# A projection's portion ahead of the transposes in TensorE's loop: group norm and attention on 8 cores

## Chip, cores and metric

One Trainium2 chip, 8 cores; each core runs the same program on 2 of the 16 images. The metric is the device time of the slowest core in microseconds. Engines: TensorE (PE; its weight loads are shown as PEld), VectorE (DVE), ScalarE (ACT), GpSimd (POOL) and SyncE (SP), which issues most DMAs.

## What is computed

The reference, cut to what matters (x is 16 x 512 x 32 x 32 f32, so c = 512 channels and t = 1024 positions an image; 8 heads of 64 channels; 32 groups):

```
xn = group_norm(x) * gn_w + gn_b
qkv = einsum('oc,bct->bot', qkv_w, xn) + qkv_b
q, k, v = split(qkv.reshape(b * 8, 192, t), 3, axis=1)
weight = softmax(einsum('bct,bcs->bts', q * scale, k * scale))
a = einsum('bts,bcs->bct', weight, v)
out = x + einsum('oc,bct->bot', proj_w, a) + proj_b
```

## The kernel before

Every operand of a matmul is held as two f16 parts, hi and lo, and a product is the sum of three matmuls (hi hi, hi lo, lo hi) in f32 in PSUM. The kernel is written with one instruction stream for each engine, each a fixed order, with semaphores between them.

After a head (statistics of image 0, its normalisation, turning and splitting the weights, the first projections) comes a loop of 128 steps, n = 64 b + i for image b. Step n carries several tiles of different age through the pipeline; a tile is 128 queries of one head against all 1024 keys:

- **scores** (L540, matmuls on L536) of tile n + 1, second half, and of tile n + 2, first half: six matmuls 64x512 that use one half of the array's rows each, the two heads of a pair side by side. They need the exponentials of tile n - 1 (`e_done`), which free their banks. VectorE then takes the row maximum (L1009 to L1018; L1025 for tiles whose two banks do not lie side by side).
- ScalarE writes the exponentials, the numerators, to `Pr` (L707) and their f16 hi part for the first 768 keys (L718); GpSimd writes the lo part (L1180), and SyncE has both turned by a DMA (L436). Those of the last 256 keys are turned by TensorE.
- **transposes** (L557, on L563): two f32 transposes 128x128 of tile n - 1 into the bank TO. They wait for the exponentials (`e_done`), for VectorE having read the tile before from TO (`tl_done`), and for the outputs' read where those shared the bank (`at_read`). Behind them ScalarE writes the hi part (L724), then VectorE the lo part (L1030).
- **filler** (L483, on L504): the portion of a projection that this step does. A projection ("item") is 12 matmuls 128x512 into the one bank FB: q and k of a pair of heads (qk), v of 128 positions (v), or the last projection (proj). `portion` (L139) splits each over 2 to 4 steps by the tables `LOOP_FILLERS` (L93), so 6, 4 or 3 matmuls a step; every step of the loop has one. Before the first portion of an item TensorE waits for `y_done`: that VectorE has scaled the item before out of FB (L1002, L1006 or L994). Items of proj also wait for `at_done`.
- **weighted_sum** (L566, on L586): 24 matmuls of tile n - 4 with v into the bank AV. It needs the turned numerators, and for each fourth tile that VectorE has divided the former sums out of AV (L1038, `on_done`).
- In steps with n % 4 == 1 from 9 on, **outputs_transposed** (L590, on L596) turns the outputs of four tiles, directly behind the scores; ScalarE reads them (L731) once the transposes of the step are done too. These are called output steps here.

VectorE's order in step n: in each fourth step the division (L1036, L1038); for image 1 the statistics in the steps of `STAT_STEPS`; row maximum of tile n + 1; lo part of the turned tile n - 1 (L1030); if an item was finished in step n, its scaling; in the steps of `NORM_STEPS` (25, 27, 29, 30, 32, 34, 35, 37) a normalised part of image 1 (L983); the first half of a row maximum. ScalarE's order: exponentials of tile n, hi part, outputs' read, hi part of the turned tile n - 1 (L724), hi part of the item finished in step n - 1 (L773), hi part of the normalised (L744). Exponentials of tile n write the buffer of tile n - 2, so they wait for the transposes and the lo part of that tile.

The finishes by the tables, step numbers from 41 on: 41, 43, 46 (v); 49, 51, 54, 56 (qk); 58, 60, 63 (v); 66, 69, 72, 75, 78, 81, 84, 86, 89, 92, 95, 97 (qk); 100, 102, 105, 108, 111, 113, 116, 119, 122, 125 and 127 (proj). Before: 2, 5, 9, 12, 16, 20, 23, 26, 28, 31, 33 (qk), 36, 38 (v).

```
634  n = b * STEPS + i
636      scores(n + 1)
638      outputs_transposed(n // 4 - 2)
640      transposes(n - 1)
646      pe.wait_ge(y_done, NUMBER[item])
650      filler(item, lo, hi)
657      weighted_sum(n - LAG)
```

Of the kernel before, what the change touches and what calls it, by code (L numbers as in the profile page):

```python
# [138 lines left out]
def portion(b, i):  # L139

    for item, start, length in LOOP_FILLERS[b]:
        if start <= i < start + length:
            edge = [12 * k // length for k in range(length + 1)]
            return item, edge[i - start], edge[i - start + 1]
    return None, 0, 0
# [45 lines left out]
def bass_groupnorm_attention_kernel(nc, x, gn_w, gn_b, qkv_w, qkv_b, proj_w, proj_b, out):  # L191
# [15 lines left out]
    with ExitStack() as ctx:  # L207
# [151 lines left out]
        def wait(eng, s, value):  # L359

            if value > 0:
                eng.wait_ge(s, value)
# [43 lines left out]
        def _(sp):  # L406
# [10 lines left out]
            def load_residual(k):  # L417

                _, b, n, m = PROJ_ORDER[k]
                wait(sp, stored[k % SLOTS], k // SLOTS * 16)  # L420
                sp.dma_start(xres[:, k % SLOTS, :], xr_v[b, m * P:(m + 1) * P, n * HALF:(n + 1) * HALF]) \
                    .then_inc(res_loaded[k % SLOTS], 16)

            def store(item):

                _, b, n, m = item
                k = PROJ_ORDER.index(item)
                sp.wait_ge(y_done, NUMBER[item] + 1)
                sp.dma_start(out_v[b, m * P:(m + 1) * P, n * HALF:(n + 1) * HALF], xres[:, k % SLOTS, :]) \
                    .then_inc(stored[k % SLOTS], 16)  # L430
# [38 lines left out]
        def _(pe):  # L469
            def w_turned(item, bank):  # L470

                m = item[2]
                if m < 12:
                    pe.wait_ge(w_loaded[m // 4], 32)
                    src = wn[:, wn_at(m)]
                else:
                    pe.wait_ge(wp_loaded, 16)
                    src = wpn[:, m - 12]
                for kc in range(KC):
                    ins = nc.tensor.transpose(bank[:, kc * P:(kc + 1) * P], src[:, kc * P:(kc + 1) * P], id32[:])  # L480
                ins.then_inc(filler_psum, 1)

            def filler(item, first=0, last=12, bank=FB[:], signal=True):  # L483

                kind, b, i0, i1 = item
                if kind == "w":
                    w_turned(item, bank)
                    return
                for n in range(first, last):
                    kc, ps, pm = FILLER_MATMULS[n]  # L490
                    if n % 3 == 0 and item in (("v", 0, 0, 0), ("v", 1, 0, 0), ("v", 1, 4, 0), ("qk", 1, 0, 0)):

                        pe.wait_ge(xn_done[kc], 1 if b == 0 else 2 if item == ("v", 1, 0, 0) else 3)
                    if kind == "qk":
                        m = (i1 // 2) * 4 + i0
                        lhsT = Wqkv[:, ps, kc, m * P:(m + 1) * P]
                        rhs = XN[:, b, pm, kc, (i1 % 2) * HALF:(i1 % 2 + 1) * HALF]
                    elif kind == "v":
                        lhsT = XN[:, b, ps, kc, i0 * P:(i0 + 1) * P]
                        rhs = Wqkv[:, pm, kc, 2 * C:3 * C]  # L500
                    else:
                        lhsT = Wp[:, ps, kc, i1 * P:(i1 + 1) * P]
                        rhs = OUTS[b][:, pm, kc, i0 * HALF:(i0 + 1) * HALF]
                    ins = nc.tensor.matmul(bank, lhsT, rhs, start=(n == 0), stop=(n == 11))  # L504
                if last == 12:
                    ins.then_inc(filler_psum, 1)

            def group_average(X, stage):

                pe.wait_ge(stat_in, X * 2 + stage + 1)  # L510
                nc.tensor.matmul(MEANS, gavg[:], spread2[:] if stage else moments[:, :, 0], start=True, stop=True) \
                    .then_inc(stat_out, 1)
# [27 lines left out]
            def scores(n):  # L540


                new = n + 1
                if new < IMAGES * STEPS and new % 4 == 0:

                    b, i = new // STEPS, new % STEPS
                    pe.wait_ge(filler_out, QKV_BEFORE[NUMBER["qk", b, tile_of(b, i)[0], 3]] + 1)

                wait(pe, e_done, n - 1)
                second = half_scores(n, 1) if n >= 0 else [None] * len(SCORE_PRODUCTS)  # L550
                first = half_scores(new, 0) if new < IMAGES * STEPS else [None] * len(SCORE_PRODUCTS)
                for last, other in zip(second, first):
                    pass
                if n >= 0:
                    (last if other is None else other).then_inc(s_done, 1)

            def transposes(n):  # L557

                pe.wait_ge(e_done, n + 1)
                wait(pe, tl_done, n)  # L560
                wait(pe, at_read, (n - 5) // 4)
                for c in range(ND, ST):
                    last = nc.tensor.transpose(TP[:, c - ND, :], Pr[:, n % 2, c * P:(c + 1) * P], id32[:])  # L563
                last.then_inc(t_done, 1)

            def weighted_sum(n):  # L566

                b, i = n // STEPS, n % STEPS
                pair, _, a = tile_of(b, i)
                h, count, k = 2 * pair + a, n // 4, n % 4  # L570
                if i == 0:

                    pe.wait_ge(filler_out, QKV_BEFORE[NUMBER["v", b, 7, 0]] + 1)
                    pe.wait_ge(ones_set, b + 1)
                if k == 0:

                    wait(pe, on_done, count)

                pe.wait_ge(tl_done, n + 1)
                pe.wait_ge(turned[n % NPT], 16 * (n // NPT + 1))  # L580
                for c in range(ST):
                    for pp, pv in PRODUCTS:
                        cols = D if pv == LO else D + 1
                        v = VL[:, b, c, h] if pv == LO else VH[:, b, c, h, 0:D + 1]
                        pt = PTD[:, n % NPT, pp, c, :] if c < ND else PTE[:, n % NPT, pp, c - ND, :]
                        last = nc.tensor.matmul(SUMS[:, k, 0:cols], pt, v,  # L586
                                                start=(c == 0 and pp == pv), stop=(c == ST - 1 and pp == LO))
                last.then_inc(av_tile, 1)

            def outputs_transposed(count):  # L590

                pe.wait_ge(on_done, count + 1)
                wait(pe, at_read, count)
                wait(pe, tl_done, min(4 * count + 8, IMAGES * STEPS))
                for j in range(2):
                    last = nc.tensor.transpose(OT[:, j * P:(j + 1) * P],  # L596
                                               on[:, 2 * j:2 * j + 2, :].rearrange("p a d -> p (a d)"), id32[:])
                last.then_inc(ot_done, 1)
# [33 lines left out]
            for b in range(IMAGES):  # L632
                for i in range(STEPS):
                    n = b * STEPS + i
                    if n + 1 < IMAGES * STEPS:
                        scores(n + 1)
                    if n % 4 == 1 and n >= 9:
                        outputs_transposed(n // 4 - 2)
                    if n >= 1:
                        transposes(n - 1)  # L640
                    item, lo, hi = portion(b, i)
                    if item:
                        if lo == 0:


                            pe.wait_ge(y_done, NUMBER[item])
                            if item[0] == "proj":

                                pe.wait_ge(at_done, 16 if item[1] == 0 else 16 + 12)
                        filler(item, lo, hi)  # L650
                    if b == 0 and i - 1 in (MEAN_STEP, VAR_STEP):

                        pe.wait_ge(stat_read, 3 if i - 1 == MEAN_STEP else 4)
                    if b == 0 and i in (MEAN_STEP, VAR_STEP):
                        group_average(1, (i == VAR_STEP) * 1)
                    if n >= LAG:
                        weighted_sum(n - LAG)
# [608 lines left out]
```

## Time and profile before

| | |
|---|---|
| time, median of 3 runs | 487.49 us (487.32 to 489.7) |
| the profiled execution, its own time | 486.33 us |
| its span, slowest core (7) | 484.6 us; all cores 479.8 to 484.6 |
| busy, share of the span | PE 429.3 us (89%), PEld 252.0 (52%), DVE 349.7 (72%), ACT 364.5 (75%), POOL 329.1 (68%) |
| granted TensorE clock | 0.98 to 0.99 on every core |
| loop | scores of the first steps at 79 us, last weighted sum at 469 us |
| chain that ended last, by engine | PE 57%, DVE 15%, ACT 8%, DMA 7%, issue 6%, POOL 4% |

How to read it: the profiled execution is one of its own, 1.16 us under the median. A busy share is an average over stages with different limits. Matmuls are pipelined: a matmul 128x512 is listed with 0.38 us, but they start 0.22 us apart, so start times tell more than durations. "Idle before, releaser" is the time for which the engine stood still and what ended it; "issue" stands where the profile shows no releaser.

### The profile page before, as it was taken

The numbers are of one execution on the slowest core, as the hardware profiler recorded it, in microseconds if no ns is written. First come the engines' busy times: TensorE is split into PE (matmuls) and PEld (weight loads), VectorE is DVE, ScalarE is ACT, GpSimd is POOL, SyncE is SP. The second block draws the span as 40 slices with busy tenths as digits, with TensorE's granted clock in tenths as the row PEclk, the third lists the DMA queues.
The fourth block names the chain that finished last, engine by engine and source line by source line (L and its number), as shares of the span: only waits on it lengthen the run. The fifth ranks groups of instructions, "written<-read, shape, count | busy, mean of one in ns | idle before, by whom it ended". The sixth has DMA issues, their size and how long they took to land.

```text
span 484.6 us, 12779 instructions; the slowest of 8 cores (479.8 to 484.6 us)
## 1 busy us (share of the span) xinstructions
PE 429.3 (89%) x5010; PEld 252.0 (52%) x5010; DVE 349.7 (72%) x688; ACT 364.5 (75%) x543; POOL 329.1 (68%) x294
## 2 busy tenths in 40 slices
PE   0339999889899878799999999999999999998985
PEld 0213653355556444456556566666565665564652
DVE  0795646888887777778776788788777777777622
ACT  1282435989788877899998899999999888887800
POOL 1062336767689888788887788788887759576821
PEclk9978999999999999999999999999999999999999
DMA  8965000887768667598888887989988999999973
GB/s 212 224 179 167 1 1 0 143 147 138 132 133 128 113 99 122 97 142 139 147 111 153 122 141 134 161 133 146 132 150 137 140 155 207 207 215 169 222 191 120
DMA packets 208742, 67.94 MB, mean 140 GB/s; under 512 B 201504, under 2 KB 201516, under 8 KB 208684
## 3 DMA queue, kind: packets, MB, share of 16 engines
q1 hardware_dynamic: 208624, 67.13, 77.8%
q8 instruction: 40, 0.66, 0.7%
q14 instruction: 18, 0.15, 0.1%
q10 hardware_dynamic: 60, 0.01, 0.0%
HBM read 12.60 MB, written 4.19 MB: 35 GB/s over the span
## 4 chain that ended last, share of the span: by engine, by line
PE 57%; DVE 15%; ACT 8%; DMA 7%; issue 6%; POOL 4%; SPq 1%; ACTq 1%; POOLq 0%; DVEq 0%
PE FB L504 20%; PE AV L586 12%; PE SC L536 12%; PE TO L563 6%; ACT Pr L707 5%; DMA out_dram<-xres 3%; POOL PHL L1180 3%; PE TO L504 3%; DVE nmax L1017 2%; DMA vec_rows<-in_L_conv_proj_b_dram 2%; DVE xc L983 2%; DVE halves L927 2%; DMA xres<-in_x_dram 2%; ACT PTE L724 2%; PE TO L596 2%
## 5 line engine op out<-in xcount | busy, mean ns | idle before, releaser
L1180 POOL TENSOR_TENSOR PHL<-Pr,PHL 128x768 f16<-128x768 f32 x128 | 210.4, 1647 | 62.2 <-ACT PHL L718 61.3
L707 ACT ACTIVATE Pr<-SC,nbias,sscale 128x1024 f32<-128x1024 f32 (+1 forms) x154 | 160.3, 1058 | 32.7 <-DVE nbias L1018 29.5
L1017 DVE TENSOR_REDUCE nmax<-SC 128x1 f32<-128x1024 f32 x102 | 124.5, 1221 | 38.1 <-PE SC L536 36.4
L718 ACT ACTIVATE PHL<-Pr 128x768 f16<-128x768 f32 x128 | 107.9, 843 | 4.1
L536 PE MATMUL SC<-QK 64*128 64x512 f16 x768 | 105.6, 379 | 2.8 <-ACT Pr L707 2.7
L586 PEld LDWEIGHTS AV<-V,PTD 128*128 128x128 f16 x2304 | 86.8, 98 | 33.1 <-DVE on L1038 3.5
L586 PE MATMUL AV<-V,PTD 128*128 128x65 f16 (+1 forms) x2304 | 90.6, 193 | 3.4 <-DVE on L1038 2.6
L504 PE MATMUL FB<-XN,Wqkv 128*128 128x512 f16 x360 | 91.0, 379 | 1.0 <-DVE yf L1006 1.0
L1030 DVE TENSOR_TENSOR PTE<-TO,PTE 128x256 f16<-128x256 f32 x128 | 53.7, 419 | 32.2 <-ACT PTE L724 30.6
L563 PE MATMUL TO<-id,Pr 128*128 128x128 f32 x256 | 53.8, 292 | 8.7 <-DVE PTE L1030 4.3
L563 PEld LDWEIGHTS TO<-id,Pr 128*128 128x128 f32 x256 | 27.1, 141 | 50.1 <-issue 39.5
L724 ACT ACTIVATE PTE<-TO 128x256 f16<-128x256 f32 x128 | 47.3, 370 | 2.9 <-PE TO L563 2.9
L504 PEld LDWEIGHTS FB<-XN,Wqkv 128*128 128x128 f16 x360 | 34.4, 98 | 27.8 <-DVE yf L1006 2.9
L586 PE MATMUL AV<-V,PTE 128*128 128x65 f16 (+1 forms) x768 | 44.2, 193 | 0.0
L1175 POOL TENSOR_TENSOR QK<-yf,QK 128x512 f16<-128x512 f32 x32 | 37.8, 1181 | 9.0 <-ACT QK L773 9.0
L504 PE MATMUL FB<-Wqkv,XN 128*128 128x512 f16 x144 | 37.3, 398 | 5.9 <-DVE Wqkv L920 5.5
L536 PEld LDWEIGHTS SC<-QK 64*128 64x128 f16 x768 | 27.5, 94 | 27.4 <-ACT Pr L707 3.9
L1175 POOL TENSOR_TENSOR V<-yf,V 128x512 f16<-128x512 f32 x16 | 18.7, 1169 | 22.3 <-ACT V L773 22.3
L586 PEld LDWEIGHTS AV<-V,PTE 128*128 128x128 f16 x768 | 31.9, 98 | 0.0
L1018 DVE TENSOR_SCALAR nbias<-nmax,sscale 128x1 f32<-128x1 f32 x128 | 27.4, 214 | 4.5
L1186 POOL TENSOR_SCALAR xres<-xres,vecs 128x512 f32<-128x512 f32 x16 | 11.0, 693 | 25.6 <-DMA xres<-in_x_dram 25.6
L773 ACT ACTIVATE QK<-yf 128x512 f16<-128x512 f32 x32 | 20.0, 624 | 9.3 <-DVE yf L1006 9.3
(131 smaller groups left out, 427.9 us busy)
## 6 DMA issues: line engine op xcount, KB each, us to landing
xc<-in_x_dram SPq DMA_DIRECT2D x8, 512.0 KB, 4.9
xres<-in_x_dram SPq DMA_DIRECT2D x16, 256.0 KB, 3.5
out_dram<-xres SPq DMA_DIRECT2D x16, 256.0 KB, 3.7
QK<-in_L_conv_qkv_w_dram SPq DMA_DIRECT2D x6, 512.0 KB, 15.7
PTD<-PHL SPq DMA_TRANSPOSE x128, 3.9
PTD<-in_L_conv_proj_w_dram SPq DMA_DIRECT2D x1, 1024.0 KB, 20.4
vec_rows<-in_L_conv_qkv_b_dram ACTq DMA_DIRECT2D x3, 2.0 KB
vec_rows<-in_L_conv_gn_w_dram ACTq DMA_DIRECT2D x1, 2.0 KB
```

The lines of the kernel that those rows point to most:

```text
L504: ins = nc.tensor.matmul(bank, lhsT, rhs, start=(n == 0), stop=(n == 11))
L536: yield nc.tensor.matmul(SC[:, bank, :], QK[rows, slot, 0, pq, t * P:(t + 1) * P], QK[rows, slot, 1, pk, half * HALF:(half + 1) * HALF], s ...
L563: last = nc.tensor.transpose(TP[:, c - ND, :], Pr[:, n % 2, c * P:(c + 1) * P], id32[:])
L586: last = nc.tensor.matmul(SUMS[:, k, 0:cols], pt, v, start=(c == 0 and pp == pv), stop=(c == ST - 1 and pp == LO))
L707: ins = nc.scalar.activation(Pr[:, n % 2, cols], banks, ACT.Exp, bias=nbias[:, n % 4:n % 4 + 1], scale=sscale[:, 0:1])
L718: nc.scalar.activation(PHL[:, n % NPHL, HI], Pr[:, n % 2, 0:DC], ACT.Copy).then_inc(ph_done, 1)
L724: nc.scalar.activation(PTE[:, n % NPT, HI], TP, ACT.Copy).then_inc(th_done, 1)
L1017: chain(v.tensor_reduce(nmax[:, q:q + 1], scores_of(n)[0][1], AX.X, ALU.max, negate=True))
L1018: v.tensor_scalar(nbias[:, q:q + 1], nmax[:, q:q + 1], sscale[:, 0:1], LOG_PS, ALU.mult, ALU.add) \
L1030: v.tensor_tensor(PTE[:, n % NPT, LO], TP, PTE[:, n % NPT, HI], ALU.subtract) \
L1175: v.tensor_tensor(lo, y, hi, ALU.subtract).then_inc(filler_out, 1)
L1180: v.tensor_tensor(PHL[:, n % NPHL, LO], Pr[:, n % 2, 0:DC], PHL[:, n % NPHL, HI], ALU.subtract).then_inc(pl_done, 1)
```

## The change

In each step the portion of the projection, with its waits, is issued ahead of the transposes of tile n - 1. The scores, `outputs_transposed`, the group averages and the weighted sum keep their places, and no other engine's stream is touched.

```
--- before.py
+++ after.py
@@ -636,8 +636,6 @@
                         scores(n + 1)
                     if n % 4 == 1 and n >= 9:
                         outputs_transposed(n // 4 - 2)
-                    if n >= 1:
-                        transposes(n - 1)
                     item, lo, hi = portion(b, i)
                     if item:
                         if lo == 0:
@@ -648,6 +646,8 @@
 
                                 pe.wait_ge(at_done, 16 if item[1] == 0 else 16 + 12)
                         filler(item, lo, hi)
+                    if n >= 1:
+                        transposes(n - 1)
                     if b == 0 and i - 1 in (MEAN_STEP, VAR_STEP):
 
                         pe.wait_ge(stat_read, 3 if i - 1 == MEAN_STEP else 4)
```

## Rows read from the trace of the kernel before

**Rows 1.** Two stretches: us, busy time (x instructions) of each engine, clock, DMA share, GB/s

```profile
83.00:205.00 122.00, 106.11 (x1320) 61.28 (x1318) 98.33 (x186) 102.10 (x152) 97.17 (x89) 1.00 0.72 124
...
205.00:455.00 250.00, 248.34 (x3208) 149.96 (x3207) 194.17 (x372) 224.08 (x324) 194.36 (x162) 1.00 0.94 154
```

**Rows 2.** Waits, 83 to 205 us: who waited for whom; us, times, longest

```profile
DVE PTE L1030 <- ACT PTE L724: 18.8, 21, 1.8
...
ACT XN L744 <- DVE xc L983: 10.6, 8, 2.2
...
PE TO L563 <- issue: 4.2, 7, 0.8
...
PE TO L563 <- DVE PTE L1030: 3.2, 6, 0.8
```

**Rows 3.** Timeline of step 54: start us, us, engine, line, operation

```profile
247.66 0.82 PE L536 MATMUL SC<-QK 64*128 64x512 f16 x6
...
248.41 0.44 PE L563 MATMUL TO<-id,Pr 128*128 128x128 f32 x2
...
248.69 1.03 PE L504 MATMUL FB<-XN,Wqkv 128*128 128x512 f16 x4
...
249.55 0.71 PE L586 MATMUL AV<-V,PTD 128*128 128x65 f16 x18
...
249.92 0.41 DVE L1030 TENSOR_TENSOR PTE<-TO,PTE 128x256 f16<-128x256 f32 x1
...
250.25 0.81 DVE L1006 TENSOR_SCALAR yf<-FB,result_scale,vecs 128x512 f32<-128x512 f32 x1
...
250.37 0.82 PE L536 MATMUL SC<-QK 64*128 64x512 f16 x6
```

**Rows 4.** Timeline of step 53, which turns outputs

```profile
244.73 0.82 PE L536 MATMUL SC<-QK 64*128 64x512 f16 x6
...
245.48 0.44 PE L596 MATMUL TO<-id,on 128*128 128x128 f32 x2
...
245.76 0.38 PE L563 MATMUL TO<-id,Pr 128*128 128x128 f32 x2
...
245.97 1.03 PE L504 MATMUL FB<-XN,Wqkv 128*128 128x512 f16 x4
...
246.38 0.46 ACT L731 ACTIVATE at<-TO,vecs 128x256 f32<-128x256 f32 x1
...
246.74 0.38 ACT L724 ACTIVATE PTE<-TO 128x256 f16<-128x256 f32 x1
...
247.10 1.21 ACT L707 ACTIVATE Pr<-SC,nbias,sscale 128x1024 f32<-128x1024 f32 x1
```

**Rows 5.** Timeline, 472 to 474 us: L596 directly behind projection matmuls

```profile
472.62 0.38 PE L596 MATMUL TO<-id,on 128*128 128x128 f32 x2
...
473.03 0.48 ACT L731 ACTIVATE at<-TO,vecs 128x256 f32<-128x256 f32 x1 [8.64 <-PE TO L596]
```

**Rows 6.** Timeline, TensorE, 80 us: projection directly behind scores

```profile
79.97 1.04 PE L504 MATMUL FB<-XN,Wqkv 128*128 128x512 f16 x4
```

**Rows 7.** Timeline of step 43, VectorE: scaling of a v projection

```profile
218.47 0.74 DVE L1002 TENSOR_SCALAR yf<-FB,result_scale 128x512 f32<-128x512 f32 x1
```

**Rows 8.** Timeline of steps 26 to 28, around the start of a projection

```profile
159.17 0.80 DVE L1006 TENSOR_SCALAR yf<-FB,result_scale,vecs 128x512 f32<-128x512 f32 x1
...
160.03 1.47 PE L504 MATMUL FB<-XN,Wqkv 128*128 128x512 f16 x6 [0.26 <-DVE yf L1006]
...
160.92 0.36 ACT L724 ACTIVATE PTE<-TO 128x256 f16<-128x256 f32 x1
...
161.32 0.42 DVE L1030 TENSOR_TENSOR PTE<-TO,PTE 128x256 f16<-128x256 f32 x1
...
161.66 1.56 DVE L983 TENSOR_SCALAR xc<-xc,slope,shift 128x512 f32<-128x512 f32 x1
...
163.26 0.63 ACT L744 ACTIVATE XN<-xc 128x512 f16<-128x512 f32 x1 [1.45 <-DVE xc L983]
```

More of the change, by code:

```diff
@@ L638, in _ @@
                         outputs_transposed(n // 4 - 2)
-                    if n >= 1:
-                        transposes(n - 1)
                     item, lo, hi = portion(b, i)
@@ L650, in _ @@
                         filler(item, lo, hi)
+                    if n >= 1:
+                        transposes(n - 1)
                     if b == 0 and i - 1 in (MEAN_STEP, VAR_STEP):
```

## Prediction

> **What bounds the kernel now.** I read the profile from the whole to the single step: busy time by stretch, who waited for whom, then the timeline of single steps. I number the loop's steps n = 0 to 127; a step begins with its scores.
>
> By stretches [rows 1], TensorE is busy 248.3 of 250 us between 205 and 455 us, where steps 40 to 125 lie. In the steps of the first image before that (83 to 205 us) it is busy 106.1 of 122, and ScalarE, VectorE and GpSimd are not full either. So the later stretch is bound by TensorE's own queue, with almost no wait in it, and the earlier one by waits that run round several engines. The waits of 83 to 205 us [rows 2] say which: VectorE waited 18.8 us for the hi part of the turned tile (L724), ScalarE 10.6 us for the normalised half (L983), and TensorE some 7.4 us ahead of its transposes (3.2 for L1030, 4.2 with no releaser named).
>
> One step of the later stretch [rows 3] (n = 54) starts at 247.66. From there: transposes at 0.75, four projection matmuls at 1.03, the weighted sum at 1.89, the next scores at 2.71. Everything follows without a gap. On VectorE the subtraction of the turned tile (L1030) starts at 2.26 and the scaling of the finished projection (L1006) at 2.59, which ends at 3.40, while the next step's projection, which needs that bank FB again, starts at 2.71 + 1.03 = 3.74. This margin of 0.3 us is what the change works on.
>
> **The change part by part.** Moved is one portion (3, 4 or 6 pairs of weight load and matmul of L504, with its waits for `y_done` and `at_done`) ahead of two transposes (L563), in TensorE's queue alone. No instruction is added or removed, no DMA is moved, and the queues of SP and GpSimd keep their order. The scores, the turning of the outputs (L596) and the weighted sum keep their places. Three things follow.
>
> *1. The seam behind the scores.* The pair of transposes takes 1.03 - 0.75 = 0.28 us behind the scores, 0.21 behind other full-array matmuls (L563 at 245.76 to the projection at 245.97 [rows 4]), since its first weight load is then hidden; its busy time is 0.38 instead of 0.44, and also 0.38 directly behind projection matmuls [rows 5]. A projection directly behind scores, as in the first pass, takes 1.04 instead of 1.03 us for four matmuls [rows 6]. So a step gains 0.28 - 0.21 - 0.01, about 0.05 us. In a step that turns outputs, L596 stays directly behind the scores and nothing is gained. Of the steps 40 to 126, 65 are without L596: 65 x 0.05 = 3.3 us gained. The bounds are 0 and 0.07 a step (the whole of 0.28 - 0.21); I take 0.05, which the rows give. The Trainium skill's page "TensorE: Matmul & The Clock Gate", section "LDWEIGHTS (loading the stationary operand)", lets a weight load depend on its columns alone; both loads have 128, so by it the swap of what stands behind the scores would gain nothing and my total would be 3.3 us higher. The rows differ from that: directly behind the scores the f32 pair is longer by 0.06 us (0.44 against 0.38 busy), the four f16 matmuls by 0.01.
>
> *2. The bank FB, at the step after a finished projection.* VectorE takes its work in order: row maximum, the turned tile's lo part (L1030), then the scaling of FB. L1030 needs L724 on ScalarE, which needs the transposes, and these now come behind the projection. From a step's start: projection at 0.75, transposes 0.86 + 0.01 later at 1.62, ScalarE able to start L724 0.41 after them (L596 at 472.62 to L731 at 473.03 [rows 5]) at 2.03, L1030 0.40 later (160.92 to 161.32 [rows 8]) at 2.43, the scaling 0.33 after that [rows 3] at 2.76. It takes 0.80 (qk) or 0.74 (v and proj, [rows 7]), and FB is free for TensorE 0.06 after its end (159.97 to 160.03 [rows 8]): at 3.62 or 3.56. The next projection wants it at 0.75 + 0.87 + 0.21 + 0.82 + 0.75 = 3.40. TensorE therefore waits 0.22 or 0.16 us. Portions of six shift both sides by the same 0.43.
>
> If the finishing step turns outputs, L596 takes 0.28, so the transposes start at 1.90, and ScalarE reads the outputs first (L731, 0.36 from start to start [rows 4]): 1.90 + 0.41 + 0.36 + 0.40 + 0.33 + 0.86 = 4.26, or 4.20. The next projection wants FB at 2.93 + 0.75 = 3.68. Wait: 0.58 or 0.52. If the next step is the one that turns outputs, its projection wants FB at 2.66 + 1.03 = 3.69, past 3.62, and nothing waits.
>
> By the filler tables, the finishes in steps 41 to 125 are 32: 15 plain (7 qk, 8 v or proj), 9 in an output step (5 qk, 4 others), 8 just ahead of one. Cost: 7 x 0.22 + 8 x 0.16 = 2.8, and 5 x 0.58 + 4 x 0.52 = 5.0, together 7.8 us. What VectorE then does later (row maximum by up to 0.4) is covered by ScalarE's and the scores' lag of two steps, over 1 us.
>
> *3. The first image, steps 1 to 39.* Here TensorE waits anyway. (a) In the first step of a projection both the transposes and FB waited, side by side; in step 27 FB came free for 160.03 only [rows 8], and the transposes had run before. Now they run behind it, 0.21 us that is no longer covered, in about 11 such steps: +2.3. The seam gains 0.05 in some 26 others: -1.3. (b) In the eight steps that normalise image 1 a single ring holds: L724 (160.92), L1030 (161.32), the normalised half (161.66), its hi part on ScalarE (163.26), the next exponentials behind it at 163.8 [rows 8]. With the transposes behind six matmuls from 160.03, L724 can start at 160.03 + 1.30 + 0.41 = 161.74, not 160.92: 0.8 us later, all of it in the ring. The same sum for the first steps 29, 32, 34 and 37 gives 0.3, 0.3, 0.4 and 0.4 past what already held L1030. Together +2.2. (c) Where a later portion stands first, it covers a wait of the transposes: at most the 7.4 us of [rows 2]; but the next wait (FB, outputs, exponentials) takes over in most of them. I take 0.9, in steps 2 to 8. Sum of 3: +2.3 - 1.3 + 2.2 - 0.9 = +2.3.
>
> At the end, the outputs' sums wait for VectorE behind the last turned tile; 0.25 us later, before a wait for a DMA: +0.2.
>
> **Sum:** -3.3 + 7.8 + 2.3 + 0.2 = **+7.0 us**. The profiled execution took 486.33 us (span 484.6), 1.16 under the median of 487.49, so it becomes 493.3; set on the median, 494.5. Under 0.5%, 2.4 us, is about what a measurement of this kernel can't tell from no change.
>
> **Rivals.**
> *A. Cover wins; not slower.* The portion ahead of the transposes covers their whole wait in the first image, 7.4 us, because TensorE's own chain, not the ring through VectorE, sets the time there. Place: steps 2 to 39. With the seam's 3.3, against 7.8 at FB: -2.9 us, 484.6. It decides from the point where more than 4.5 of the 7.4 us survive the next wait. For it: the waits are real. Against: VectorE's 18.8 and ScalarE's 10.6 us in the same stretch show TensorE waiting with them.
> *B. ScalarE becomes the bound.* It is busy 224 of 250 us [rows 1], and in output steps its next exponentials (L707) would start 0.66 us late (1.90 + 0.41 + 0.36 + 0.36 = 3.03 against 2.37 [rows 4]). If that went through to the scores in all 22 such steps: +14.5, total 509. Against: exponentials started at 3.0 end at 4.3 (1.21 us [rows 4]), and the scores that need them start two steps on, at 5.6.
> *C. Each boundary costs nothing* because FB's scaling is not behind L1030 in effect: only the other terms are left, -0.8 us, 486.7. It needs a margin 0.22 larger than computed; VectorE's order is fixed, so I give it little.
>
> **How the numbers follow.** The sum as worked out: 0.72. A: 0.10. B: 0.08. C: 0.05. A mixture in which the first image costs far more (the ring's delays adding to one another): 0.05, about 500. The range: its low end takes the seam at 0.07 (-4.6), FB at 7.8, the first image at -2 (with 5.2 for (c)), about +1.4, so 489; its high end takes the seam at 0 and the first image at three times its size, 7.8 + 6.9 + 0.2 = 15, so 502.5. A, C and most of B are outside of it. Slower by over 0.5% has my sum, B and the mixture: 0.85. A and C are split between within 0.5% (0.10) and faster (0.05).
>
> **What would show it.** Transposes at 1.62 of a step, pairs of 0.38 busy instead of 0.44; weighted sums at 1.83; plain steps of 2.66. A wait of TensorE at FB for L1006, L1002 and L994 of some 8 us between 205 and 465, about 0.2 in plain and 0.5 to 0.6 behind output steps, where [rows 1] leave room for 2 at most. L1030 waiting for L724 in each step. In steps 27 to 37 later exponentials. Wrong: FB's wait under 3 us, plain steps still of 2.71, or waits of the scores for L707.

## The result and the profile after

The changed kernel takes 499.63 us in the median of 4 runs (495.52 to 501.61), beside 488.60 for 4 runs of the kernel before: ratio 1.0229, 95% interval 1.0185 to 1.0273, so 9 to 13 us slower. Forecast were 7.0 us more and a range of 489.0 to 502.5. The profiled execution took 498.56 us. Some executions of every kernel run in a slower state, in which the cores of one die or of both have a lower granted clock and take some per cent longer; the times and ratios here leave these out.

From the page of the kernel after (slowest core, 6): span, busy time, granted clock by slices of 12.4 us, and groups of instructions with busy time, mean duration, idle time before them and what ended most of it.

```profile
span 496.8 us, 12779 instructions; the slowest of 8 cores (490.2 to 496.8 us)
...
PE 433.3 (87%) x5010; PEld 256.4 (52%) x5010; DVE 349.6 (70%) x688; ACT 366.8 (74%) x543; POOL 329.7 (66%) x294
...
PEclk9999999999899788899999999999999999999999
...
L707 ACT ACTIVATE Pr<-SC,nbias,sscale 128x1024 f32<-128x1024 f32 (+1 forms) x154 | 160.1, 1058 | 6.8 <-DVE nbias L1018 6.5
...
L1030 DVE TENSOR_TENSOR PTE<-TO,PTE 128x256 f16<-128x256 f32 x128 | 54.2, 424 | 70.2 <-ACT PTE L724 68.1
...
L724 ACT ACTIVATE PTE<-TO 128x256 f16<-128x256 f32 x128 | 48.3, 377 | 28.5 <-PE TO L563 28.4
...
L563 PE MATMUL TO<-id,Pr 128*128 128x128 f32 x256 | 49.7, 276 | 0.0
```

From the page of the kernel before:

```profile
L1030 DVE TENSOR_TENSOR PTE<-TO,PTE 128x256 f16<-128x256 f32 x128 | 53.7, 419 | 32.2 <-ACT PTE L724 30.6
...
L724 ACT ACTIVATE PTE<-TO 128x256 f16<-128x256 f32 x128 | 47.3, 370 | 2.9 <-PE TO L563 2.9
```

TensorE is busy 4 us longer with the same instructions, and the span is 12 us longer. Two idle times have grown: ScalarE stands 28.5 us ahead of L724 until the transposes are done (2.9 before), and VectorE 70.2 us ahead of L1030 until L724 is (32.2 before). ScalarE's idle time ahead of L707, most of it a wait for the row maximum, has shrunk from 32.7 to 6.8 us. The transposes (L563) never wait any more. In slice 11 and in slices 14 to 17 (161 to 211 us) the granted clock is below 9 tenths, which is the other half of the story.

TensorE's waits at FB on core 6, 205 to 470 us (us in total, times, longest):

```profile
PE FB L504 <- DVE yf L1006: 4.1, 12, 0.5
PE FB L504 <- DVE yf L1002: 2.1, 3, 1.2
PE FB L504 <- DVE xres L994: 1.7, 4, 0.5
```

Before, this stretch had one such wait of 0.2 us. The 1.2 us is step 39's, and the list leaves out the shortest waits and part of each, as the ends of matmuls are modelled. From the starts of the matmuls I get the full sum: 23 waits in steps 41 to 125, 3.8 us behind plain finishing steps and 4.6 behind output steps, together 8.4 us.

Step 54 after, which finishes a projection, and the start of 55 (start, duration, engine, line):

```profile
257.16 0.82 PE L536 MATMUL SC<-QK 64*128 64x512 f16 x6
...
257.91 1.04 PE L504 MATMUL FB<-XN,Wqkv 128*128 128x512 f16 x4
...
258.57 0.36 PEld L563 LDWEIGHTS TO<-id,Pr 128*128 128x128 f32 x2
258.79 0.38 PE L563 MATMUL TO<-id,Pr 128*128 128x128 f32 x2
...
259.00 0.71 PE L586 MATMUL AV<-V,PTD 128*128 128x65 f16 x18
259.20 0.39 ACT L724 ACTIVATE PTE<-TO 128x256 f16<-128x256 f32 x1
...
259.62 0.42 DVE L1030 TENSOR_TENSOR PTE<-TO,PTE 128x256 f16<-128x256 f32 x1
...
259.82 0.82 PE L536 MATMUL SC<-QK 64*128 64x512 f16 x6
259.96 0.81 DVE L1006 TENSOR_SCALAR yf<-FB,result_scale,vecs 128x512 f32<-128x512 f32 x1
...
260.82 1.47 PE L504 MATMUL FB<-XN,Wqkv 128*128 128x512 f16 x6 [0.18 <-DVE yf L1006]
```

Against [rows 3]: projection at 0.75, transposes at 1.63, weighted sum at 1.84, next scores at 2.66. The transposes' first weight load now starts 0.22 us ahead of them, behind the projection's last matmul, and the pair is 0.38 busy. L724 starts 0.41 after the transposes, L1030 another 0.42 on (0.40 in [rows 8]), L1006 0.34 behind it, and FB is taken up at 260.82: 1.00 into step 55 instead of 0.75, a wait of 0.25 where 0.22 was forecast (the row's 0.18 counts from the modelled end of the scores).

The end of step 49, which turns outputs, and the start of step 50 (its scores start at 244.53):

```profile
243.90 0.48 ACT L731 ACTIVATE at<-TO,vecs 128x256 f32<-128x256 f32 x1 [0.48 <-PE TO L563]
...
244.27 0.38 ACT L724 ACTIVATE PTE<-TO 128x256 f16<-128x256 f32 x1
...
244.68 0.42 DVE L1030 TENSOR_TENSOR PTE<-TO,PTE 128x256 f16<-128x256 f32 x1 [0.76 <-ACT PTE L724]
245.03 0.80 DVE L1006 TENSOR_SCALAR yf<-FB,result_scale,vecs 128x512 f32<-128x512 f32 x1
...
245.88 1.47 PE L504 MATMUL FB<-XN,Wqkv 128*128 128x512 f16 x6 [0.54 <-DVE yf L1006]
```

ScalarE's output read stands until the transposes are done, L724 follows 0.37 later, and FB is taken up at 1.35 instead of 0.75: 0.60 us, forecast 0.58.

Taken apart by steps, from the starts of the scores (us; lowest to highest of the 8 cores, in the profiled executions):

| kernel | steps 1 to 40 | 40 to 112 | 112 to 125 |
|---|---|---|---|
| before | 124.9 to 125.0 | 206.0 | 36.8 to 38.8 |
| after | 129.0 to 132.9 | 210.8 to 210.9 | 37.6 to 39.1 |

So the loss has two halves: 4.1 to 8.0 us before step 40, which differs from core to core, and 4.8 and 0.8 us behind it, 5.7 us before rounding. There the cores agree, except in the last steps (experiment 6). From step 125 to TensorE's last matmul it is 28.1 us in both, in the median of the cores, though single cores differ by up to 4 us.

**The first half depends on the clock.** Step 27 on core 6 and on core 3, TensorE's rows from its scores to the next ones:

```profile
160.48 0.82 PE L536 MATMUL SC<-QK 64*128 64x512 f16 x6 [1.55 <-ACT Pr L707]
162.80 2.74 PE L504 MATMUL FB<-XN,Wqkv 128*128 128x512 f16 x6 [1.50 <-DVE yf L1006]
165.34 0.63 PE L563 MATMUL TO<-id,Pr 128*128 128x128 f32 x2
165.76 1.20 PE L586 MATMUL AV<-V,PTD 128*128 128x65 f16 x18
...
167.22 1.46 PE L536 MATMUL SC<-QK 64*128 64x512 f16 x6
```

```profile
158.71 0.82 PE L536 MATMUL SC<-QK 64*128 64x512 f16 x6 [1.53 <-ACT Pr L707]
161.03 1.47 PE L504 MATMUL FB<-XN,Wqkv 128*128 128x512 f16 x6 [1.50 <-DVE yf L1006]
162.34 0.38 PE L563 MATMUL TO<-id,Pr 128*128 128x128 f32 x2
162.56 0.71 PE L586 MATMUL AV<-V,PTD 128*128 128x65 f16 x18
...
163.39 0.82 PE L536 MATMUL SC<-QK 64*128 64x512 f16 x6
```

On both cores TensorE has stood for 1.5 us ahead of the scores (ScalarE's exponentials) and 1.5 us ahead of FB. On core 3 six matmuls then take 1.31 us to the next start and the step 4.68; on core 6 they run at half the clock, 2.54 us, the transposes 0.42 instead of 0.22, the weighted sum 1.46 instead of 0.83, and the step takes 6.74 us. In the kernel before, TensorE's stands in this step were shorter, as the transposes ran between them:

```profile
157.71 0.82 PE L536 MATMUL SC<-QK 64*128 64x512 f16 x6 [0.17 <-ACT Pr L707]
159.36 0.41 PE L563 MATMUL TO<-id,Pr 128*128 128x128 f32 x2 [0.83 <-issue]
```

The third one there is the 0.26 us at FB [rows 8]. The stretch of 130 to 215 us on core 6 and on core 3 (length, busy time of PE, PEld, DVE, ACT, POOL, granted clock, DMA share, GB/s):

```profile
130.00:215.00 85.00, 73.36 (x838) 42.84 (x839) 58.46 (x107) 64.96 (x97) 64.39 (x66) 0.88 0.63 104
```

```profile
130.00:215.00 85.00, 70.83 (x890) 42.02 (x889) 62.05 (x116) 67.87 (x100) 68.40 (x69) 0.98 0.69 110
```

Of the two levels, 2.4 and 1.2 GHz, core 6 was at the lower one for some 20 of 85 us (0.88 = 1 - 0.12, and 0.12 x 85 x 2 = 20), core 3 for 3. Over the 8 cores the first stretch follows this number: 129.0 and 129.2 us at 0.98, 130.4 to 130.9 at 0.92 to 0.94, 132.9 at 0.88 and 0.89. In the kernel before it was 1.00 on six cores and 0.98 on two, with no difference in time. My reading, which experiment 5 tests: since the change the transposes of the ring (the chain of waits through ScalarE and VectorE that sets the time here) stand behind matmuls that follow such a wait, so the lower clock now lengthens the ring.

### The profile page after: what moved, and what is told of

Read it like the earlier page. It is cut to its first block, busy times and chain, and to the rows that moved or that the text cites. A ratio compares the mean times of both kernels' runs of the same rounds, so it can differ in the third digit from the quotient of the medians.

```text
span 496.8 us, 12779 instructions; the slowest of 8 cores (490.2 to 496.8 us)
## 1 busy us (share of the span) xinstructions
PE 433.3 (87%) x5010; PEld 256.4 (52%) x5010; DVE 349.6 (70%) x688; ACT 366.8 (74%) x543; POOL 329.7 (66%) x294
## 4 chain that ended last, share of the span: by engine, by line
PE 61%; DVE 16%; ACT 8%; issue 7%; DMA 4%; POOL 3%; ACTq 1%; SPq 0%; DVEq 0%; POOLq 0%
PE FB L504 27%; PE SC L536 11%; PE AV L586 11%; PE TO L563 5%; DVE yf L1006 4%; ACT PTE L724 3%; ACT Pr L707 3%; PE TO L504 3%; PE TO L596 2%; DMA vec_rows<-in_L_conv_proj_b_dram 2%; DMA out_dram<-xres 2%; DVE xres L994 1%; POOL PHL L1180 1%; DVE xc L983 1%; DVE halves L927 1%
## 5 line engine op out<-in xcount | busy, mean ns | idle before, releaser
L1180 POOL TENSOR_TENSOR PHL<-Pr,PHL 128x768 f16<-128x768 f32 x128 | 210.4, 1645 | 73.0 <-ACT PHL L718 72.2
L707 ACT ACTIVATE Pr<-SC,nbias,sscale 128x1024 f32<-128x1024 f32 (+1 forms) x154 | 160.1, 1058 | 6.8 <-DVE nbias L1018 6.5
L536 PE MATMUL SC<-QK 64*128 64x512 f16 x768 | 108.0, 387 | 5.2 <-ACT Pr L707 5.0
L504 PE MATMUL FB<-XN,Wqkv 128*128 128x512 f16 x360 | 94.3, 390 | 11.0 <-DVE yf L1006 10.4
L1030 DVE TENSOR_TENSOR PTE<-TO,PTE 128x256 f16<-128x256 f32 x128 | 54.2, 424 | 70.2 <-ACT PTE L724 68.1
L586 PE MATMUL AV<-V,PTD 128*128 128x65 f16 (+1 forms) x2304 | 92.2, 195 | 5.4 <-DVE on L1038 4.1
L586 PEld LDWEIGHTS AV<-V,PTD 128*128 128x128 f16 x2304 | 88.2, 99 | 8.3 <-DVE on L1038 4.7
L724 ACT ACTIVATE PTE<-TO 128x256 f16<-128x256 f32 x128 | 48.3, 377 | 28.5 <-PE TO L563 28.4
L504 PEld LDWEIGHTS FB<-XN,Wqkv 128*128 128x128 f16 x360 | 30.3, 99 | 64.6 <-issue 20.6
L563 PE MATMUL TO<-id,Pr 128*128 128x128 f32 x256 | 49.7, 276 | 0.0
L563 PEld LDWEIGHTS TO<-id,Pr 128*128 128x128 f32 x256 | 36.1, 143 | 25.6 <-issue 2.2
L731 ACT ACTIVATE at<-TO,vecs 128x256 f32<-128x256 f32 x32 | 15.2, 475 | 23.2 <-PE TO L563 12.9
L504 PEld LDWEIGHTS FB<-Wqkv,XN 128*128 128x128 f16 x144 | 13.2, 101 | 27.5 <-issue 6.7
```

Source lines behind the costliest of these rows:

```text
L536: yield nc.tensor.matmul(SC[:, bank, :], QK[rows, slot, 0, pq, t * P:(t + 1) * P], QK[rows, slot, 1, pk, half * HALF:(half + 1) * HALF], s ...
L586: last = nc.tensor.matmul(SUMS[:, k, 0:cols], pt, v, start=(c == 0 and pp == pv), stop=(c == ST - 1 and pp == LO))
L707: ins = nc.scalar.activation(Pr[:, n % 2, cols], banks, ACT.Exp, bias=nbias[:, n % 4:n % 4 + 1], scale=sscale[:, 0:1])
L724: nc.scalar.activation(PTE[:, n % NPT, HI], TP, ACT.Copy).then_inc(th_done, 1)
L1030: v.tensor_tensor(PTE[:, n % NPT, LO], TP, PTE[:, n % NPT, HI], ALU.subtract) \
L1180: v.tensor_tensor(PHL[:, n % NPHL, LO], Pr[:, n % 2, 0:DC], PHL[:, n % NPHL, HI], ALU.subtract).then_inc(pl_done, 1)
```

## Experiments

All times are medians; ratios are to the kernel before, measured together with it, with 95% intervals. The time of a single stretch is that of the profiled executions. "The table" is at the end of this section.

**1. Only from step 40 on (e1_late).** The transposes stay first in the steps before.

```diff
                     item, lo, hi = portion(b, i)
+                    first = n < 40
+                    if n >= 1 and first:
+                        transposes(n - 1)
                     if item:
...
-                    if n >= 1:
+                    if n >= 1 and not first:
                         transposes(n - 1)
```

> The portion ahead of the transposes only from step 40 on. Theory 1 (FB comes free late behind the turned tile's lo part, less the seam): steps 40 to 125 take as long as in the changed kernel, some 248.5 us against 242.8 before on most cores, and the steps before them as long as before: +5 us, ratio 1.010. Theory 2 (the loss lies in the first image's rings and in the lower granted clock there): below +2 us. Either way the granted clock is 0.98 to 0.99 as before.

Measured: 493.59 us, ratio 1.0122 (1.0087 to 1.0157). Steps 1 to 40 take 124.9 us as before, 40 to 112 take 210.8 to 211.7. The loss behind step 40 is real and its own; theory 2 alone falls. The expected ratio of 1.010 lies inside the interval; what the profiled execution shows above it lies in steps 112 to 125 (37.6 to 40.8 us, see 6).

**2. Only before step 40 (e2_early).** As above with `first = n >= 40`.

> The portion ahead of the transposes only in steps 0 to 39. Theory 1 (only the rings around the turned tile are longer): +2 to +4 us, as worked out before the result. Theory 2 (TensorE stands longer in the first image, its granted clock falls to half for parts of 160 to 210 us, and the rings hold the transposes, which are then slower): +4 to +8 us, ratio 1.008 to 1.016, with the granted clock below 1 between 140 and 215 us, and steps 27 and 32 of over 6 us on the cores where it falls.

Measured: 494.01 us, ratio 1.0130 (1.0099 to 1.0160). Steps 1 to 40: 129.0 to 132.8 us, granted clock 0.88 to 0.98 between 130 and 215 us; steps 40 to 112: 206.0 as before. Both theories had their half: the two parts add up, 1.2% and 1.3% for 2.3%, and in the first image it is theory 2's size.

**3. Scaling ahead of the lo part (e3_scale_first).** TensorE's order as changed, and on VectorE:

```diff
-                    if n >= 1:
-                        transposed_lo(n - 1)
                     item = finished(n)
                     if item:
                         filler_scaled(item)
+                    if n >= 1:
+                        transposed_lo(n - 1)
```

> The changed kernel, with VectorE scaling a finished projection ahead of the turned tile's lo part instead of behind it. Theory 1: FB's wait in steps 40 to 125 (about 8 us) is gone, since the scaling then starts at the end of the row maximum (2.33 of a step) and FB is free at 3.2, before 3.40; the seam's gain of 3.3 us shows: these steps take 242.8 - 3.3 = 239.5 us, and the whole is 1.3% faster than the changed kernel or more, +2 to +4 us against before (what is left is the first image). Rival (TensorE waits for something else at FB, or the late lo part only moves the wait to the transposes): less than 3 us is won back.

Measured: 486.37 us, ratio 0.9974 (0.9948 to 1.0000): 2.5% less than the changed kernel, and at or just below the kernel before. Steps 40 to 112 take 204.5 us on seven cores, 6.4 less than in the changed kernel. TensorE's waits of its slowest core, 205 to 460 us:

```profile
PE TO L596 <- DVE PTE L1030: 1.9, 3, 0.9
PE SC L536 <- ACT Pr L707: 1.4, 2, 0.9
```

No wait at FB is left; 1.9 us of waits for the lo part moved to the turning of the outputs. This shows the cause of the second half: the scaling of FB stood behind L1030, and L1030 behind the transposes. Steps 40 to 125 gained less than expected (240.9 to 244.5 us against 239.5). The whole came out better than expected because the first image gained more (123.2 to 124.8 us); experiment 8 says why.

**4. Not in a finishing portion (e4_not_last).** `first = hi == 12`.

> The portion ahead of the transposes except where it finishes a projection. Theory 1: FB's wait is gone in steps 40 to 125, since in a finishing step the transposes run first and the scaling starts at 2.59 as before; the seam's gain stays in the steps that finish nothing, 65 less 23, so 42 x 0.05 = 2 us: these steps take 240.7 us. In the first image the loss stays, as its starts of projections still have the transposes behind them: +2 to +6 in all. Rival: if the loss of steps 40 to 125 came from any late transposes, two thirds of it stay, +4 us there.

Measured: 493.41 us, ratio 1.0111 (1.0080 to 1.0142). Steps 1 to 40: 127.7 to 130.9 us. Steps 40 to 112: 206.7 to 207.8, so 3 to 4 of the 4.8 us are won back, but the expected gain below 206.0 isn't there. The rival (two thirds stay) is refuted; my sum missed the start of the next step: there the projection stands right behind the scores and wants FB at 2.71 + 0.75 = 3.46, just when the scaling ends (2.59 + 0.80 + 0.06 = 3.45), and where ScalarE is late it waits 0.1 to 0.25. The margin of 0.3 in the kernel before was the transposes' own 0.28 us in front of the next portion.

**5. TensorE kept busy (e5_busy).** The changed kernel, and in steps 16, 26 and 31 the 24 matmuls of the weighted sum are issued three times into the same bank, each time starting the sum anew, so that only the last counts.

```diff
-                        weighted_sum(n - LAG)
+                        weighted_sum(n - LAG, 3 if n in (16, 26, 31) else 1)
```

> The changed kernel, with the weighted sum of steps 16, 26 and 31 done three times over, the last of which counts: 72 more short matmuls, 1.4 us each time, where TensorE otherwise stands for 1.5 us or more. Theory 3 (the part of the loss beyond 3.5 us in the first image comes from the clock granted after TensorE has stood in steps 26, 27, 31 and 32): the granted clock between 130 and 215 us stays at 0.97 or more on most cores, and steps 1 to 40 take 128 to 129.5 us on all cores instead of 129.0 to 132.9; the whole is 2 us faster than the changed kernel. Rival (the stretch is longer for another reason and the clock only follows): steps 1 to 40 stay at up to 132.9 us. If the standing of steps 27 and 32 ahead of FB, which this doesn't fill, is enough for the clock to fall, nothing changes.

Measured: 494.00 us, ratio 1.0163 (1.0125 to 1.0200), 3 us less than the changed kernel with more work in it (as ratios to the kernel before; the two intervals just overlap, and the stretches decide). Steps 1 to 40: 127.7 to 127.8 us on six cores, 128.1 and 129.2 on the two whose granted clock between 130 and 215 us was 0.98 and 0.96; it was 1.00 on the others, as on core 0:

```profile
130.00:215.00 85.00, 73.66 (x1014) 45.53 (x1016) 62.57 (x116) 68.86 (x104) 69.53 (x69) 1.00 0.66 112
```

The time of steps 40 to 112 is the changed kernel's, 210.9. So the clock is the cause and not a mark of something else: with it kept, the first image loses 2.8 us (127.7 against 124.9) instead of 4.1 to 8.0. (The repeats in step 16 lengthen it by 1.4 us, and TensorE stands 1.4 us less in step 17, so they are not in the 2.8.)

It isn't one execution's chance: over all runs, the mean granted clock of a whole execution was 0.98 or less for 23 of 32 cores of the changed kernel and 34 of 48 of experiment 2, but for none of 48 here and none of 216 of the kernel before beside it. The changed kernel itself was not run again beside this experiment. In the old order the low clock costs less: core 4 of experiment 1, in the old order up to step 39, was at 0.94 between 130 and 215 us, and its step 32 took 5.85 us instead of 4.45. But steps 33 to 39 were 1.4 us shorter, as TensorE waited less, and steps 1 to 40 took 125.2 us, 0.3 more than on most cores. The cores of the changed kernel at 0.94 took 130.4 to 130.9. The low stretches don't lie at quite the same steps (none at step 27 in the old order), so this bears my reading of the ring out without proving it. What makes the clock fall further on one core than on another stays open.

**6. Not in a starting portion (e6_not_first).** `first = lo == 0`.

> The portion ahead of the transposes except where it starts a projection. Theory 1: in the first image the transposes no longer stand behind a wait for FB, so steps 1 to 40 take 125 us or a little less, as before; in steps 40 to 125 the next projection wants FB only behind two transposes, at 3.69 against 3.62, so the waits of the plain finishes go and those of the nine output steps shrink to 0.3: 2.7 us of waits, a seam's gain of 42 x 0.05 = 2.1 us, 243.4 us. Whole: 0 to +1 us. Rival (what costs is that the finishing step's transposes are late): waits at FB as in the changed kernel, +4 us or more.

Measured: 490.05 us, ratio 1.0071 (1.0046 to 1.0096). Steps 1 to 40: 124.9 to 125.1 us on six cores, 125.8 and 125.9 on two; the first image's loss is gone, so it came from the starting portions, whose wait for FB the transposes then stood behind. Steps 40 to 112: 207.1 us; the plain waits are gone and those behind output steps are 0.33 us where 0.3 was expected. Yet the whole lost 3.5 us where 0 to 1 was expected. In the profiled execution, which with 492.88 us was 2.8 above the median, the loss lies in steps 112 to 125: 36.9 us on two cores, 39.0 to 41.6 on six. GpSimd's waits between 380 and 460 us, of core 6 here and of core 0 of the kernel before:

```profile
POOL xres L1189 <- DMA xres<-in_x_dram: 18.7, 7, 3.8
```

```profile
POOL xres L1186 <- DMA xres<-in_x_dram: 4.1, 6, 1.4
```

GpSimd takes the residual's bias (L1186, here L1189) in order with the numerators' lo part (L1180), so a residual load that lands late holds up the numerators, then the exponentials, then the scores. This wait varies from core to core, in the kernel before too: 4.1 us on core 0, with 36.8 us for the steps, but 14.4 on core 3, with 38.8. It isn't a full account: core 0 here waited 11.8 us and still took 36.9 for the steps. So a difference of up to 4 us between two kernels can sit in these 13 steps; that the late loads cause it is my reading, which no run tests, nor why they landed later in some kernels.

**7. Both orders (e7_both).** `first = lo == 0` and VectorE's order of experiment 3.

> The portion ahead of the transposes except where it starts a projection, and VectorE scales a finished projection ahead of the turned tile's lo part. Theory 1: no waits at FB in steps 40 to 125, 242.8 - 2.1 = 240.7 us, and a first image of 125 us or less: 2 us faster than before, the same as the changed kernel with the scaling moved alone or a little better. Rival (the late lo part costs as much at the turning of the outputs): within 1 us of before.

Measured: 484.30 us, ratio 0.9945 (0.9919 to 0.9971). Steps 1 to 40: 121.1 to 121.7 us, 3.2 to 3.8 less than before, where 125 or a little less was expected. Steps 40 to 112: 205.0, 1.0 less than before; steps 40 to 125 took 241.6 to 246.6 where 240.7 was expected. The rival (within 1 us of before) is refuted by the whole, which is 2.7 us faster.

**8. VectorE's order alone (e8_before_scale).** The kernel before with the edit of experiment 3.

> The kernel before, with VectorE's scaling of a finished projection ahead of the turned tile's lo part; TensorE's order as before. It says how much of the gain of the same move in the changed kernel is its own. Theory 1: steps 40 to 125 are bound by TensorE and had no wait at FB, so they stay at 242.8 us; in the first image the transposes, which wait for the lo part, start later in finishing steps while FB comes free 0.4 us sooner: between -2 and +2 us. Rival (the scaling first is a gain by itself, which the new order of TensorE doesn't need): 2 us or more faster than before.

Measured: 484.24 us (8 runs), ratio 0.9940 (0.9914 to 0.9967). The rival holds: steps 1 to 40 take 121.6 us, 3.3 less than before, while 40 to 112 stay at 206.2. In the rings of the first image FB now comes free sooner: in step 27 it is taken up at 1.90 instead of 2.32. This move alone gains as much against the kernel before as experiment 7 and more than experiment 3, so what they gain in the first image is VectorE's order, not TensorE's. Behind step 40 it is the reverse: 206.2 with TensorE's order as before, 204.5 with the changed one (experiment 3).

**9. Each order where it was best (e9_mix).** `first = lo == 0 and n < 40` and VectorE's order of experiment 3.

> VectorE scales a finished projection ahead of the turned tile's lo part throughout; the portion stands ahead of the transposes except, before step 40, where it starts a projection. If the effects of the two moves add up stretch by stretch, steps 1 to 40 take 121.2 us (as with the same order in an earlier run) against 124.9 before, and steps 40 to 112 204.5 against 206.0: 5 us less than before in both, ratio 0.988 to 0.994 by what the last projections' residual loads take back. If the late lo part makes the turning of the outputs wait more than that, the ratio is above 0.995.

Measured: 483.78 us, ratio 0.9932 (0.9903 to 0.9961). Steps 1 to 40: 121.1 to 121.8 us and 123.1 on one core; 40 to 112: 204.1 to 205.6. The ratio is inside the expected range. It beats both kernels of the case, by 0.7% and, through the ratios, 2.9%. Against experiments 7 and 8 its interval leaves open whether it is better.

| kernel | ratio | steps 1 to 40 | 40 to 112 | 112 to 125 |
|---|---|---|---|---|
| e1_late | 1.0122 | 124.9 to 125.2 | 210.8 to 211.7 | 37.6 to 40.8 |
| e2_early | 1.0130 | 129.0 to 132.8 | 206.0 to 206.1 | 36.8 to 38.7 |
| e3_scale_first | 0.9974 | 123.2 to 124.8 | 204.5 to 205.2 | 36.4 to 39.3 |
| e4_not_last | 1.0111 | 127.7 to 130.9 | 206.7 to 207.8 | 37.4 to 42.3 |
| e5_busy | 1.0163 | 127.7 to 129.2 | 210.9 | 37.6 to 39.3 |
| e6_not_first | 1.0071 | 124.9 to 125.9 | 207.1 | 36.9 to 41.6 |
| e7_both | 0.9945 | 121.1 to 121.7 | 205.0 to 205.1 | 36.6 to 41.5 |
| e8_before_scale | 0.9940 | 121.6 to 121.9 | 206.2 | 36.8 to 39.4 |
| e9_mix | 0.9932 | 121.1 to 123.1 | 204.1 to 205.6 | 36.8 to 38.8 |

## Why the prediction was right, and where it was off

The direction, the two places and the mechanism at FB held; the term of the first image was mis-sized by 1.8 to 5.7 us, on the slowest cores by more than twice its own size. Term by term the runs give -2.7 + 8.4 + (4.1 to 8.0), 9.8 to 13.7 us by core, beside 11.0 measured; the forecast 7.0 is below the measured interval of 9 to 13.

*1. The seam.* Forecast 0.05 us in each step without outputs, 3.3 in all. Plain steps went from 2.71 to 2.66 or 2.67 us. Steps 40 to 125 lost 5.7 us net with 8.4 us of waits, so the seam gave 2.7. The rule cited from the Trainium skill ("TensorE: Matmul & The Clock Gate", "LDWEIGHTS (loading the stationary operand)"), by which the exchange would have gained nothing, is not what these rows show. The same page's "Step-by-step: what each phase is for" says that TensorE pulls a weight load ahead of matmuls in flight where the row groups don't conflict or where it goes to the background weight buffer. The trace agrees that loads are pulled ahead: behind the projection the transposes' load starts 0.22 us early, while behind the scores it started with them.

*2. FB.* Forecast 7.8 us, 0.22 or 0.16 behind plain finishes and 0.58 or 0.52 behind output steps; the profile shows 8.4, with 0.18 to 0.30 and 0.55 to 0.60. Two plain ones were larger (0.47 at step 64, 0.37 at 123), where ScalarE was still late from the step before. Experiment 3 shows that it is this chain, experiment 1 that it stands alone.

*3. The first image.* Forecast +2.3; measured 4.1 to 8.0. With the clock kept (experiment 5) it is 2.8. That sum was near, its parts were not: up to step 9 the change gains 0.4 us where I took 0.9, the steps 24 to 26 lose 1.5 us (0.5 at a wait for FB in 24, 1.0 in 26, where the exponentials come later) where I had nearly nothing, and the starts at 27 and 32, which I priced at 0.8 and 0.3, cost 0.2 each. What failed is what the term left out: it priced every matmul at the full clock, as the rows of before show them, though the change put transposes behind TensorE's longest stands. The clock then fell for up to 20 us and added 1.3 to 5.2 us. The slowest core sets the time, and it is one where it fell longest. That the range held is in part luck: its high end allowed the first image 6.9 us, with no clock in it, and the slowest cores lost 8.0. The mixture rival, with a chance of 0.05, named a costlier first image and about 500 us, nearer to the 499.63 measured than my 494.5, but for another reason, delays adding up.

*4. The end.* Forecast +0.2; none is seen in the median of the cores, whose spread would hide it.

*The rivals.* A needed the covered waits to survive; TensorE's waits ahead of the transposes did go from 7.4 us [rows 2] to nothing, and the next waits took over, as at step 6 and step 9. B: behind step 40 the profile lists no wait of the scores for ScalarE, though its wait for row maxima shrank; it had the slack of two steps. C is refuted by the waits at FB.

## What to carry to other kernels

Before moving work ahead of a short step in a bound engine's queue, follow the short step's result through the in-order queues of the other engines until it comes back: here two transposes held up a hi part, a lo part and then the scaling that frees the very bank which the moved work needs. The cure was in the other queue: let the instruction that frees the bottleneck's buffer go ahead of the one that waits. Price a ring that contains TensorE also at the lower clock if TensorE stands for long in front of it.

## What was unexpected of the hardware

After two stands of 1.5 us, with 0.8 us of scores between them and 2.7 us of work before, the granted clock fell to 1.2 GHz on core 6 and stayed at 2.4 on core 3, with the same program (steps 26 and 27). Some 10 us at the lower level (0.94 = 1 - 0.06, and 0.06 x 85 x 2 = 10) cost 0.3 us on a core with one order of the same instructions and about 3 on cores with the other (experiment 5). And steps 40 to 112, without any clock loss, took 206.0 us before and 210.8 to 210.9 after on all 8 cores, while the 13 steps with residual loads spread by 1.5 to 2 us in these two kernels and by up to 5 in the experiments.
